# An attention and expert-choice FFN layer: query and key weights first, tokens only centred ahead of the projections, plain fp32 products, scores laid out by tile

## The chip, the cores and the metric

The kernel runs on the 8 cores of one Trainium2 chip. Each core takes one of the 8 sequences (256 tokens, 128 features) and works alone; nothing passes between cores. The metric is the device time of the slowest core, in microseconds. A core has five engines, each with its own queue of instructions that it works through in order: PE (TensorE, matmuls; its weight loads are listed as PEld), DVE (VectorE), ACT (ScalarE), POOL (GpSimd) and SP, which here only starts transfers. They wait for one another on semaphores.

## The reference, cut to what matters

```python
xn = (x - mean(x)) / sqrt(var(x) + 1e-5)            # per token
q = xn @ Wq.T ; k = xn @ Wk.T ; v = xn @ Wv.T       # 8 heads of 128
g = sigmoid(xn @ Wg.T + bg)
q = rms_norm(q) * gain ; k = rms_norm(k)            # per token and head
# four chunks of 64 tokens; inside a chunk:
y_in = softmax(mask(q @ k.T / sqrt(128))) @ v
# from chunk to chunk: state = state * exp(sum(log g)) + k.T @ v ; y_cross = q @ state
attn = (y_in + y_cross) @ Wo.T
# expert choice: each of 8 experts takes the 64 tokens with the highest probability
probs = softmax(xn @ gate_w) ; gates, m = top_k(probs.T, 64)
ffn = scatter_add(gates * (gelu(xn[m] @ w1) @ w2))  # as bf16
out = x + attn + ffn
```

## The kernel before, in words

Tokens lie in two tiles `t` of 128 rows, heads in two groups `g` of 4. Everything is issued by hand: each engine has one list of steps (`pe_steps`, `act_steps`, `dve_steps`, `pool_steps`), each step counts its engine's semaphore up by one, and a wait names the step it needs. No scheduler changes the order.

The stages of one core:

- Loads: SP starts `x`, then value weights of group 0 (`wv`, `wo`), a small tensor with gate weights and biases, the query and key weights of both groups (`wq`, `wk`), then the value weights of group 1. After the expert probabilities are known it writes them to DRAM (`probs_dram`), reads them back to all partitions (`probs_row`), and loads `w1` and `w2`.
- Front: DVE takes mean and variance, ACT and DVE the inverse root `rstd`, DVE the normalised tokens `xn`. PE turns them (`tokens_T`), and ACT and DVE copy them out as `xT` and as a high and a low part in fp32r (`xT_hl`). The query and key weights get the same high and low parts: ACT writes the high one (`weights_hi`), POOL subtracts (line 314).
- `project(g, t, w)`: one 128x512 product of tile `t` with the weights `w` ("q" or "k") of group `g`. Except for the first it is three fp32r products (high by high, low by high, high by low; `SPLIT`). `value_weights(g)` multiplies `Wv` by `Wo` ahead of time, head by head; `values_in(t, g)` is again three fp32r products (line 395).
- Norms: ACT squares a projection (`squares`, with DVE's `square_sums`; or `squares_accum`, which sums on ACT), ACT takes Ln and Exp (`rsqrt`), DVE makes one Newton step (`root`) and scales (`scale`). PE turns the scaled heads (`turn`), ACT copies them out (`turned`).
- Scores: `diag(g)` computes the four 64x64 chunks of each head (`DB`), chunk by partition half; `cross(g, n)` the products between chunks. DVE takes the maximum (`softmax_max`), ACT the exponentials (`exps`), DVE the inverse sums (`softmax_inverse`), POOL multiplies (`softmax_norm`, step `attn`), PE turns them (`turn_attn`), ACT copies them to `AT` (`attn_T`). `values_out(g, dst)` sums over heads into the output tile `dst`.
- Routing: DVE compares every token's probability with all others (`ranked`, 16 steps, needs `probs_row`), makes one-hots (`hot`), PE gathers tokens, `up`, gelu, `turn_hidden`, `down`. ACT scales the result into a high part (step `yh`), DVE makes the low one (`yl`), and 8 fp32r products of 256 columns scatter both parts back (line 600). ACT copies the low sum (`moe_l`), DVE adds, rounds and adds the residual (steps `moe`, `out0`, `res1`, `out1`).

Of the kernel before, what the change touches and what calls it, by code (L numbers as in the profile page):

```python
# [12 lines left out]
N_CORES = 8  # L13


def norm_attention_and_expert_choice_ffn_kernel(
    nc: bass.Bass,
    x: bass.AP,
    small: bass.AP,
# [9 lines left out]
    fp32 = mybir.dt.float32  # L29
# [8 lines left out]
    P, HT, D = x.shape  # L38
    T = HT * P
    H = wv.shape[1]  # L40
    E, F = w1.shape[1:]
# [13 lines left out]
    WARM_UP = 7  # L55
    assert P == D == 128 and HT == 2 and NG == 2 and T == 4 * C and PE_ == 2 and E == H

    def bc(ap, *shape):
# [3 lines left out]
    pe_steps = ["xT0", "xT1", "logits", "p00q", "p01q", "p00k", "p01k", "pT", "N0", "p10q", "decay", "p10k", "p11k", "N1",  # L62
# [4 lines left out]
    act_steps = ["ln_v", "rs", "wh_q0", "xT0", "xTh0", "wh_k0", "wh_q1", "wh_k1", "zexp", "gexp", "zln", "s00q", "s01q", "s00k",  # L67
# [4 lines left out]

    def root_steps(g, t):
# [3 lines left out]
    dve_steps = ["st0", "st1", "mv0", "mv1", "var", "nw1", "nw2", "rstd", "xn0", "xn1", "causalb", "xT1", "xTh1", "xTl", "slot",  # L77
                 "z", "gmax", "zn", "gsh", "za", "gsum", "ginv", "logg", "probs", "m00q", "m01q", "m00k", "m01k"]
    dve_steps += root_steps(0, 0) + ["n00q", "ra01", "n00k", "rb01", "rn01", "n01q", "ms10", "n01k"]
    dve_steps += root_steps(1, 0) + ["n10q", "n10k", "decay", "m11k"] + ranks[0:1] + ["N1"] + ranks[1:2]  # L80
    dve_steps += root_steps(1, 1) + ["max0", "n11q", "n11k"]
    dve_steps += ranks[2:6] + ["inv0"] + ranks[6:] + ["max1", "hot0", "hot1", "cw00", "cw01"]
    dve_steps += ["picked", "inv1", "cw10", "cw11", "gate0", "gate1", "hT0", "hT1", "hT2", "hT3",
                  "yl0", "yl1", "yl2", "yl3", "res0", "moe", "out0", "res1", "out1"]
    pool_steps = ["eps", "eps2", "ident0", "ident", "causal0", "causal1", "causal2", "later0", "later", "whole0", "whole", "slot_i",
                  "identb", "tie0"]
    pool_steps += ["tie1", "gain", "wl_q0", "wl_k0", "wl_q1", "wl_k1", "ms00", "ms01", "Nh0", "Nl0", "tie2", "AT0", "AT1",
                   "ms11", "Nh1", "Nl1", "attn0",
                   "xnh", "xnl", "part0", "part1", "left1", "part2", "left2", "part3", "attn1"]
# [3 lines left out]
    with ExitStack() as ctx:  # L93
# [7 lines left out]


        x_in = sb("x_in", [P, HT, D])
        small_in = sb("small_in", [P, H + E + H + 1])
        gates_w, bg_in, gain_in = small_in[:, 0:H + E], small_in[:, H + E:2 * H + E], small_in[:, 2 * H + E:]
        wqk_in = sb("wqk_in", [P, 2, H * P])
        wqk_hl = sb("wqk_hl", [P, 2, 2, H * P], fp32r)
# [881 lines left out]
```

## Time and profile before

| | us |
|---|---|
| runs shown | 60.32, 61.25, 62.64 (median 61.25) |
| profiled execution: span of the slowest core (core 4) | 58.8 |
| spans of the 8 cores | 55.8 to 58.8 |
| PE busy / DVE / ACT / POOL | 48.7 / 38.3 / 35.8 / 21.1 |

For the profiled execution the page gives the span, from a core's first instruction to its last; the runs shown give the device time, and their median lies 2.45 us above that span. All times below are from the start of the span. Busy time is not a limit by itself: PE is busy for 83% of the span, but what sets the end is found in the chain of waits.

### The profile page before, as it was taken

The page shows a single profiled execution, that of the slowest core. Times are in us where ns is not written, and L with a number is a line of the kernel's source. Part 1 is how long each engine was busy: PE and PEld are TensorE (multiplying, and loading weights), DVE is VectorE, ACT ScalarE, POOL GpSimd, SP SyncE. Part 2 cuts the span into 40 slices and gives each one's busy share as a digit, 9 for nine tenths or more (in the row PEclk, how much of TensorE's full clock was granted, in tenths as well). Part 3 has the DMA queues.
Part 4 walks back from the last instruction along what each step waited for, and adds up shares of the span by engine and source line. Part 5 has one row for each costly group of instructions (what it writes and reads, how often), then busy time and mean ns, then how long its engine had stood idle before and what let it go on. Part 6 is the DMA issues. An engine that isn't in the chain of part 4 may idle for free.

```text
span 58.8 us, 1206 instructions; the slowest of 8 cores (55.8 to 58.8 us)
## 1 busy us (share of the span) xinstructions
PE 48.7 (83%) x401; PEld 38.1 (65%) x403; DVE 38.3 (65%) x110; ACT 35.8 (61%) x124; POOL 21.1 (36%) x44
## 2 busy tenths in 40 slices
PE   0795069999989989893299989899999999999930
PEld 0793079657568777792288578888434467989920
DVE  0068108997999999599999999965604323634340
ACT  4330029507969999794699955999849972240200
POOL 4776017999028891058005976000700000000000
PEclk9999999999999999999985599999999999999999
DMA  0599899200000779899999999600000000000011
GB/s 0 109 49 272 225 385 379 106 0 0 0 6 0 142 114 176 332 382 312 324 290 276 290 349 360 245 17 0 0 0 0 0 0 11 0 0 0 0 45 45
DMA packets 3190, 7.70 MB, mean 131 GB/s; under 512 B 488, under 2 KB 880, under 8 KB 3184
## 3 DMA queue, kind: packets, MB, share of 16 engines
q1 hardware_dynamic: 3184, 7.62, 44.9%
q8 instruction: 3, 0.05, 0.3%
q14 instruction: 3, 0.02, 0.1%
HBM read 7.48 MB, written 0.14 MB: 130 GB/s over the span
## 4 chain that ended last, share of the span: by engine, by line
PE 45%; DMA 24%; DVE 15%; ACT 7%; issue 2%; SPq 1%; DVEq 0%
DMA probs_row<-probs_dram 12%; DMA wo_in<-wo_T 10%; PE bank L438 10%; PE bank L465 7%; PE bank L482 6%; PE bank L395 6%; PE bank L474 4%; ACT sq L622 3%; ACT AT L659 3%; DMA probs_dram<-probs_T 2%; DVE xT_hl L860 2%; PE bank L424 2%; DVE slot L862 2%; DVE zn L869 2%; PE bank L406 2%
## 5 line engine op out<-in xcount | busy, mean ns | idle before, releaser
L807 DVE SCALAR_TENSOR_TENSOR sq<-probs_row,probs,tie 128x256 bf16<-128x256 f32 x16 | 8.0, 554 | 0.6 <-DMA probs_row<-probs_dram 0.6
L374 PE MATMUL bank<-wqk_hl,xT_hl 128*128 128x512 f32 x21 | 7.3, 474 | 0.0
L395 PE MATMUL bank<-wvo_hl,xT_hl 128*128 128x512 f32 x12 | 4.8, 540 | 2.1 <-DVE qk L792 2.1
L938 DVE COPY hid_T<-bank 128x512 f32<-128x512 f32 x4 | 2.8, 692 | 5.7 <-PE bank L474 5.7
L438 PE MATMUL bank<-vS,AT 128*128 128x128 f32 x48 | 6.2, 279 | 0.2 <-ACT AT L659 0.2
L438 PEld LDWEIGHTS bank<-vS,AT 128*128 128x128 f32 x48 | 5.8, 191 | 0.6 <-ACT AT L659 0.3
L374 PEld LDWEIGHTS bank<-wqk_hl,xT_hl 128*128 128x128 f32 x21 | 4.3, 216 | 2.1 <-DVE xT_hl L860 0.5
L314 POOL TENSOR_TENSOR wqk_hl<-wqk_in,wqk_hl 128x512 fp32r<-128x512 f32 x4 | 5.2, 1298 | 1.3 <-ACT wqk_hl L617 1.1
L677 ACT ACTIVATE ex<-bank,neg_max 128x64 f32<-128x64 f32 x16 | 4.8, 325 | 1.3 <-DVE neg_max L813 1.3
L381 PE MATMUL bank<-wo_in,wv_in 128*128 128x128 f32 x16 | 3.3, 338 | 2.6 <-DMA wo_in<-wo_T 2.6
L792 DVE TENSOR_TENSOR qk<-bank,rn 128x512 f32<-128x512 f32 x8 | 5.3, 684 | 0.1
L281 POOL TENSOR_TENSOR attn<-ex,sinv 128x512 f32<-128x512 f32 x2 | 2.1, 1065 | 8.7 <-DVE sinv L818 5.0
L389 PE MATMUL bank<-ident,qk 128*128 128x128 f32 x32 | 4.7, 287 | 0.3 <-DVE qk L792 0.3
L490 PE MATMUL bank<-ident 128*128 128x128 f32 x14 | 3.4, 433 | 1.8 <-POOL ident L287 1.8
L617 ACT ACTIVATE wqk_hl<-wqk_in 128x512 fp32r<-128x512 f32 x4 | 2.4, 631 | 4.1 <-DMA wqk_in<-wq_T 4.1
L381 PEld LDWEIGHTS bank<-wo_in,wv_in 128*128 128x128 f32 x16 | 2.8, 242 | 3.0 <-issue 2.9
L395 PEld LDWEIGHTS bank<-wvo_hl,xT_hl 128*128 128x128 f32 x12 | 2.8, 260 | 2.7 <-DVE qk L792 2.2
L389 PEld LDWEIGHTS bank<-ident,qk 128*128 128x128 f32 x32 | 3.7, 144 | 1.1 <-DVE qk L792 0.8
L465 PE MATMUL bank<-w_in,picked 128*64 128x512 f32 x16 | 4.3, 618 | 0.0
L490 PEld LDWEIGHTS bank<-ident 128*128 128x128 f32 x14 | 3.1, 330 | 1.8 <-POOL ident L287 1.8
L482 PE MATMUL bank<-w_in,hid_T 128*64 128x128 f32 x64 | 3.9, 276 | 0.0
L659 ACT ACTIVATE AT<-bank 64x256 f32<-64x256 f32 x8 | 3.0, 378 | 1.3 <-PE bank L424 1.2
(135 smaller groups left out, 117.2 us busy)
## 6 DMA issues: line engine op xcount, KB each, us to landing
w_in<-w SPq DMA_DIRECT2D x8, 512.0 KB, 13.0
probs_row<-probs_dram SPq DMA_DIRECT2D x2, 512.0 KB, 7.3
wv_in<-wv SPq DMA_DIRECT2D x2, 256.0 KB, 5.8
wo_in<-wo_T SPq DMA_DIRECT2D x2, 256.0 KB, 6.2
wqk_in<-wq_T SPq DMA_DIRECT2D x2, 256.0 KB, 6.0
wqk_in<-wk_T SPq DMA_DIRECT2D x2, 256.0 KB, 6.2
x_in<-x SPq DMA_DIRECT2D x1, 128.0 KB, 2.3
out<-res_out SPq DMA_DIRECT2D x2, 64.0 KB, 1.6
```

Of the source, the lines that this page charges most:

```text
L314: done(f"wl_{name}{g}", pool.tensor_tensor(wqk_hl[:, w, 1, cols], wqk_in[:, w, cols], wqk_hl[:, w, 0, cols].bitcast(fp32), ALU.subtract))
L374: mm = pe.matmul(PJ[g][w][t][:, :], xT_hl[:, a, rows], wqk_hl[:, wi, b, cols], start=(n == 0), stop=(n == 2))
L381: mm = pe.matmul(N_B[g][:, h * P:(h + 1) * P], wv_in[:, G * g + h, :], wo_in[:, G * g + h, :], start=True, stop=True)
L389: mm = pe.transpose(T_B[g][w][t][:, h * P:(h + 1) * P], qk[:, g, t, "qk".index(w), h * P:(h + 1) * P], ident[:, :])
L395: mm = pe.matmul(V_B[t][g][:, :], xT_hl[:, a, t * P:(t + 1) * P], wvo_hl[:, b, g * GW:(g + 1) * GW], start=(n == 0), stop=(n == 2))
L438: mm = pe.matmul(OB[dst][:, 0:D], AT[:, g, h, blk, :], vS[:, src, g * G + h, :], start=(g == 0 and term == terms[0]), stop=(g == NG - 1 an ...
L465: mm = pe.matmul(UPB[i][j * K:(j + 1) * K, :], picked[:, e * K:(e + 1) * K], w1_in[:, e, :], start=True, stop=True)
L482: mm = pe.matmul(YB[i][j * K:(j + 1) * K, 0:D], hid_T[:, i, f, j * K:(j + 1) * K], w2_in[:, 2 * i + j, f, :], start=(f == 0), stop=(f == F ...
L490: pe.matmul(bank[4][:, 0:P], ident[:, :], ident[:, :], start=True, stop=True)
L677: ins = act.activation(ex[:, g, n, :], DB[g][:, n * C:(n + 1) * C], ACT.Exp, bias=neg_max[:, g, n:n + 1], accum_out=ssum[:, g, n:n + 1])
L792: dve.tensor_tensor(qk[:, g, t, w, :].rearrange("p (h d) -> p h d", h=G), PJ[g][name][t][:, :].rearrange("p (h d) -> p h d", h=G), bc(rn[: ...
L807: done(f"rank{e}{t}", dve.scalar_tensor_tensor(out=sq[:, t, e, :].bitcast(bf16), in0=probs_row[:, e, :], scalar=probs[:, t, e:e + 1], in1= ...
```

## The change

- SP loads `x` and the small tensor in one transfer (`xs`), then the query and key weights of both groups, then the value weights.
- DVE only centres the tokens ahead of PE (`xc`); the projections work on centred tokens. The epsilon of the root mean square is scaled by each token's variance instead (`ev`, `evh`, on POOL), the logits are multiplied by `rstd` (step `lg`), the values when they are copied (`values`). POOL makes `xn` later, for the gather alone.
- All products of the projections and values are plain fp32. The high and low parts and the steps that make them are gone (`weights_hi`, `wl_*`, `xTh`, `xTl`, `Nh`, `Nl`). The number of warm-up products ahead of the tokens is 5 instead of 7, and there are 1 and 2 more around the logits.
- Scores lie by tile on the partition halves; `cross` is split in `ends` and `cross`, and ACT copies in fewer, larger pieces. The sums of the exponentials go to PSUM.
- PE and DVE follow a new order: `turn_attn(0)` ahead of `diag(1)`; DVE makes the roots and scales of group 1 ahead of all ranks, and `inv0` after the eighth rank.
- The scatter is plain fp32 with 128 columns, behind eight products of `values_out`; `yl` and `moe_l` are gone.

```diff
-            load_values(0)
-            sp.dma_start(small_in[:, :], small).then_inc(load_s, 16)
             load_queries_keys(0)
             load_queries_keys(1)
+            load_values(0)
             load_values(1)
...
-                if (g, t, w) == (0, 0, "q"):
-
-                    pe.wait_ge(load_qk[g][wi], 16)
-                    mm = pe.matmul(PJ[g][w][t][:, :], xT[:, rows], wqk_in[:, wi, cols], start=True, stop=True)
-                else:
-                    pe.wait_ge(pool_step, pool_at[f"wl_{w}{g}"])
-                    for n, (a, b) in enumerate(SPLIT):
-                        mm = pe.matmul(PJ[g][w][t][:, :], xT_hl[:, a, rows], wqk_hl[:, wi, b, cols], start=(n == 0), stop=(n == 2))
-                done(f"p{g}{t}{w}", mm)
+                pe.wait_ge(load_qk[g][wi], 16)
+                done(f"p{g}{t}{w}", pe.matmul(PJ[g][w][t][:, :], xT[:, rows], wqk_in[:, wi, cols], start=True, stop=True))
...
+            def ends(g):
+                for h in range(G):
+                    for t in range(HT):
+                        o = t * P
+                        mm = pe.matmul(EB[g][t * C:(t + 1) * C, h * C:(h + 1) * C], kT[:, g, h, o:o + C],
+                                       qT[:, g, h, o + C:o + P], start=True, stop=True, skip_group_check=True)
+                done(f"ends{g}", mm)
+
+            def cross(g):
+                for h in range(G):
+                    mm = pe.matmul(XB[g][:, h * P:(h + 1) * P], kT[:, g, h, 0:P], qT[:, g, h, P:T], start=True, stop=True)
+                done(f"cross{g}", mm)
...
             for t in range(HT):
-                done(f"xn{t}", dve.tensor_scalar(xn[:, t, :], x_in[:, t, :], mv[:, t, 0:1], rstd[:, t:t + 1],
-                                                 ALU.subtract, ALU.mult))
...
+                after(f"mv{t}")
+                done(f"xc{t}", dve.tensor_scalar(xc[:, t, :], x_in[:, t, :], mv[:, t, 0:1], None, ALU.subtract))
```

PE in the middle of the program. Before, from the last scores of group 0 to the first outputs; L395 is `values_in`, L389 `turn`, L400 and L406 `diag`, L424 `turn_attn`, L416 to L418 `cross`, L438 `values_out`:

```order
L418 MATMUL bank<-qT,kT 64x64
L395 MATMUL bank<-wvo_hl,xT_hl 128x512 x3
L389 MATMUL bank<-ident,qk 128x128 x8
L395 MATMUL bank<-wvo_hl,xT_hl 128x512 x6
L400 MATMUL bank<-causal_b,ident_b 128x512
L406 MATMUL bank<-kT,qT 64x64 x16
L424 MATMUL bank<-ident,attn 128x128 x4
```

In the changed kernel, the same stretch; L361 is `values_in`, L356 `turn`, L392 `turn_attn`, L365 and L371 `diag`, L380 `ends`, L386 `cross`, L405 `values_out`:

```order
L386 MATMUL bank<-qT,kT 128x128 x4
L361 MATMUL bank<-wvo,xT 128x512
L356 MATMUL bank<-ident,qk 128x128 x8
L361 MATMUL bank<-wvo,xT 128x512
L356 MATMUL bank<-ident,qk 128x128 x8
L392 MATMUL bank<-ident,attn 128x128 x4
L365 MATMUL bank<-causal_b,ident_b 128x512
L371 MATMUL bank<-kT,qT 64x64 x16
L380 MATMUL bank<-qT,kT 64x64 x8
L386 MATMUL bank<-qT,kT 128x128 x4
L361 MATMUL bank<-wvo,xT 128x512 x2
L405 MATMUL bank<-vS,AT 128x128 x8
```

The turn of the attention of group 0 now stands ahead of the scores of group 1, and the values of group 1 stand behind them.

DVE in the same part of the program. Before, from the first rank to the inverse sums; L807 is a rank, L770, L779 and L781 the root, L813 the maximum, L792 `scale`, L818 the inverse sums:

```order
L807 SCALAR_TENSOR_TENSOR sq,rank<-probs_row,probs,tie 128x256
L770 TENSOR_TENSOR ra<-r 128x8
L779 TENSOR_TENSOR rb<-ra,ms 128x8
L781 SCALAR_TENSOR_TENSOR rn<-rb,r 128x8
L813 TENSOR_REDUCE neg_max<-bank 128x8
L792 TENSOR_TENSOR qk<-bank,rn 128x512 x2
L807 SCALAR_TENSOR_TENSOR sq,rank<-probs_row,probs,tie 128x256 x4
L818 RECIPROCAL sinv<-ssum 128x8
```

In the changed kernel; L752 is the maximum, L712, L718 and L720 the root, L731 `scale`, L746 a rank, L762 the cross weights, L757 the inverse sums:

```order
L752 TENSOR_REDUCE neg_max<-bank 128x8
L712 TENSOR_TENSOR ra<-r 128x8
L718 TENSOR_TENSOR rb<-ra,ms 128x8
L720 SCALAR_TENSOR_TENSOR rn<-rb,r 128x8
L731 TENSOR_TENSOR qk<-bank,rn 128x512 x2
L746 SCALAR_TENSOR_TENSOR sq,rank<-probs_row,probs,tie 128x256 x2
L762 TENSOR_TENSOR AT<-bank,decay 128x4x128
L746 SCALAR_TENSOR_TENSOR sq,rank<-probs_row,probs,tie 128x256 x6
L757 RECIPROCAL sinv<-bank 128x8
```

All roots and scales now stand ahead of the first rank, and eight ranks and the cross weights ahead of the inverse sums of group 0.

PE at the end of the program, before: L438 is `values_out` of group 1, L600 the scatter.

```order
L438 MATMUL bank<-vS,AT 128x128 x5
L600 MATMUL bank<-y_hl,onehot_T 128x256 x8
L438 MATMUL bank<-vS,AT 128x128 x7
```

And in the changed kernel:

```order
L405 MATMUL bank<-vS,AT 128x128 x8
L555 MATMUL bank<-y,onehot_T 128x128 x8
L405 MATMUL bank<-vS,AT 128x128 x4
```

Three more products of `values_out` now stand ahead of the scatter, whose eight products are 128 columns of plain fp32.

## Rows read from the trace of the kernel before

**Rows 1.** Spans and granted TensorE clock of the cores

```profile
core 4: 58.8 us, clock 0.971
core 6: 55.8 us, clock 1.000
```

**Rows 2.** Chain that ended last, core 4: start us, us, what

```profile
1.65 6.02 DMA wo_in<-wo_T
...
17.55 6.83 DMA probs_row<-probs_dram
...
28.41 0.61 DVE qk L792
...
37.43 2.05 PE bank L438 x16
...
56.48 0.29 DVE res_out L954
```

**Rows 3.** Timeline of PE, core 4, around the idle stretch

```profile
29.07 0.97 PE L395 MATMUL bank<-wvo_hl,xT_hl 128*128 128x512 f32 x3 [2.10 <-DVE qk L792]
```

**Rows 4.** Timelines of DVE and POOL, core 4, front

```profile
11.99 0.16 DVE L867 TENSOR_REDUCE gmax<-bank 128x2 f32<-128x16 f32 x1
12.10 1.22 DVE L869 TENSOR_SCALAR zn<-z 128x16 f32<-128x16 f32 x1
...
9.25 5.43 POOL L314 TENSOR_TENSOR wqk_hl<-wqk_in,wqk_hl 128x512 fp32r<-128x512 f32 x4 [1.05 <-ACT wqk_hl L617]
```

**Rows 5.** Timeline of PE, core 4, first half: start us, us, engine, line, operation

```profile
1.84 3.36 PE L490 MATMUL bank<-ident 128*128 128x128 f32 x14 [1.84 <-POOL ident L287]
...
9.65 0.87 PE L499 MATMUL bank<-small_in,xT 128*128 128x16 f32 x4
10.36 2.05 PE L370 MATMUL bank<-wqk_in,xT 128*128 128x512 f32 x2
...
14.86 0.38 PE L508 MATMUL bank<-ident,probs 128*8 128x128 f32 x2
...
16.77 1.88 PE L374 MATMUL bank<-wqk_hl,xT_hl 128*128 128x512 f32 x6
18.50 1.05 PE L381 MATMUL bank<-wo_in,wv_in 128*128 128x128 f32 x8
19.39 1.04 PE L389 MATMUL bank<-ident,qk 128*128 128x128 f32 x8
...
24.48 1.15 PE L406 MATMUL bank<-kT,qT 128*64 128x64 f32 x32
```

**Rows 6.** Landing of the two `wv` loads, core 4

```profile
DMA to landing us min/median/max: 5.1/5.8/6.5
```

**Rows 7.** Chain that ended last, core 6: first projection

```profile
9.14 1.89 PE bank L370 x2
```

**Rows 8.** Groups by line: products of `up`, pairs of 64 rows

```profile
L465 PE MATMUL bank<-w_in,picked 128*64 128x512 f32 x16 | 4.3, 618 | 0.0
```

**Rows 9.** Core 1's page: granted TensorE clock in 40 slices of 1.47 us, tenths

```profile
PEclk9999995555799999999955899999999999999999
```

**Rows 10.** Timelines of ACT, DVE and POOL, core 4, middle

```profile
28.45 0.32 ACT L677 ACTIVATE ex<-bank,neg_max 128x64 f32<-128x64 f32 x1 [1.32 <-DVE neg_max L813]
...
30.78 0.73 ACT L646 ACTIVATE qT<-bank,gain_c 128x512 f32<-128x512 f32 x1
...
34.16 0.48 DVE L807 SCALAR_TENSOR_TENSOR sq<-probs_row,probs,tie 128x256 bf16<-128x256 f32 x1
...
36.60 0.68 DVE L813 TENSOR_REDUCE neg_max<-bank 128x8 f32<-128x512 f32 x1
...
31.52 1.09 POOL L281 TENSOR_TENSOR attn<-ex,sinv 128x512 f32<-128x512 f32 x1 [3.72 <-ACT qT L646]
```

**Rows 11.** Timelines of PE and DVE, core 4, end

```profile
52.48 1.38 PE L438 MATMUL bank<-vS,AT 128*128 128x128 f32 x10
53.62 1.19 PE L600 MATMUL bank<-y_hl,onehot_T 128*128 128x256 f32 x8
```

More of the change, by code:

```diff
@@ L81, in norm_attention_and_expert_choice_ffn_kernel @@
[L81 to L86, printed above, removed]
@@ new lines, in norm_attention_and_expert_choice_ffn_kernel @@
+    dve_steps += root_steps(0, 0) + ["n00q", "ra01", "n00k", "rb01", "rn01", "n01q", "n01k", "decay", "m10k"]
+    dve_steps += root_steps(1, 0) + ["n10q", "n10k", "m11k"] + ["max0"] + root_steps(1, 1) + ["n11k", "n11q"]
+    dve_steps += ranks[0:2] + ["cw0"] + ranks[2:8] + ["inv0"] + ranks[8:] + ["max1", "hot0", "hot1", "cw1"]
+    dve_steps += ["picked", "inv1", "gate0", "gate1", "hT0", "hT1", "hT2", "hT3", "moe", "res0", "out0", "res1", "out1"]
+    pool_steps = ["ident0", "ident", "eps", "causal0", "causal1", "causal2", "later0", "later", "whole0", "whole", "gain",
+                  "slot_i", "ev", "evh", "identb", "tie0", "tie1", "tie2", "ms00", "ms01", "AT0", "AT1", "xn0", "xn1", "xnh", "xnl",
+                  "ms10", "ms11", "part0", "part1", "left1", "part2", "left2", "part3", "attn0", "attn1"]
@@ L338, in _ @@
-            value_weights_hi(1)
-            value_weights_lo(1)
-            softmax_norm(0)
+            pool.wait_ge(dve_step, dve_at["rstd"])
+            for t in range(HT):
+                done(f"xn{t}", pool.tensor_scalar(xn[:, t, :], xc[:, t, :], rstd[:, t:t + 1], 0.0, ALU.mult, ALU.add))
             done("xnh", pool.tensor_copy(xn_h[:, :, :], xn[:, :, :]))
             done("xnl", pool.tensor_tensor(xn_l[:, :, :], xn[:, :, :], xn_h[:, :, :], ALU.subtract))
+            mean_squares(1, 0)
@@ L538, in _ @@
             diag(0)
-            cross(0, 0)
-            pe.wait_ge(dve_step, dve_at["N1"])
-            cross(0, 1)
-            pe.wait_ge(dve_step, dve_at["n11q"])
+            ends(0)
+            cross(0)
+            pe.wait_ge(act_step, act_at["N1"])
+            values_in(0, 0)
+            turn(1, 0, "q")
+            turn(1, 0, "k")
+            pe.wait_ge(act_step, act_at["V00"])
             values_in(1, 0)
-            pe.wait_ge(dve_step, dve_at["n11k"])
+            turn(1, 1, "k")
             turn(1, 1, "q")
-            pe.wait_ge(act_step, act_at["V00"])
-            turn(1, 1, "k")
-            pe.wait_ge(act_step, act_at["T10k"])
-            pe.wait_ge(pool_step, pool_at["Nl1"])
+            pe.wait_ge(dve_step, dve_at["cw0"])
+            turn_attn(0)
+            pe.wait_ge(act_step, act_at["T11q"])
+            diag(1)
+            ends(1)
+            cross(1)
             values_in(0, 1)
+            pe.wait_ge(act_step, act_at["V10"])
             values_in(1, 1)
-            pe.wait_ge(act_step, act_at["T11k"])
-            pe.wait_ge(act_step, act_at["exp0"])
-            diag(1)
-            turn_attn(0)
-            pe.wait_ge(act_step, act_at["V10"])
-            cross(1, 0)
-            pe.wait_ge(act_step, act_at["V01"])
-            cross(1, 1)
             done("O00", values_out(0, 0))
@@ L836, in _ @@
                 done(f"mv{t}", dve.bn_aggr(mv[:, t, :], stats[:, t, :]))
-            after("mv1")
+            for t in range(HT):
+                after(f"mv{t}")
+                done(f"xc{t}", dve.tensor_scalar(xc[:, t, :], x_in[:, t, :], mv[:, t, 0:1], None, ALU.subtract))
             done("var", dve.tensor_scalar(var[:, :], mv[:, :, 1], LN_EPS, None, ALU.add))
```

434 lines of the change are left out of this document (183 added, 251 removed), and 15 rows, old and new, of tables (act_steps, pe_steps).

## The prediction

> **What bounds the kernel now.** I read the spans of the cores first: the slowest, core 4, takes 58.8 us, the fastest, core 6, 55.8 us, with a full granted clock [rows 1]. So 3 us of the metric are bad luck of one core, and a reader should ask of each part whether it removes luck or work. Then the chain that ended last, on core 4 [rows 2]. Its first large piece is the wait for the value weights, which land at 7.67 us. Then comes a front of small steps on DVE and ACT up to the store of the probabilities, then 6.83 us of reading them back. DVE's first rank waits for that, and the roots of group 1 stand behind that rank, so PE sits idle for 2.10 us before 29.07 [rows 3]. From 37.43, where the output products begin, nearly everything is PE, until the last add begins at 56.48 [rows 2]; the span ends 2.27 us later. From 37.43 on, then, each microsecond on PE is one of the result, and before that the question is which engine is late.
>
> **Part 1, the front.** The old front is held by loads, by the high and low parts, and by the clock. POOL subtracts for 5.43 us from 9.25 on [rows 4], and while it does so a DVE step of 16 columns (`zn`) takes 1.22 us where its neighbour `gmax`, which reads from PSUM, takes 0.16 [rows 4]. The Trainium skill ("SBUF — State Buffer", Who interferes with whom) states a rule for this: a DVE instruction with two SBUF inputs or in a two-port mode waits for the whole GpSimd instruction. The trace agrees with that rule for `zn`. In the changed kernel those subtractions are gone.
>
> New front: tokens land at about 3.1, statistics end at 4.0, two centring steps take it to 4.7, PE's second turn ends at 4.95. DVE copies it behind the root of the variance, at 5.6; the logits take 0.87 at the low clock [rows 5], to 6.4. Two warm-up products (3.36 us for seven, 0.48 each [rows 5]) end at 7.3. The first projection needs `wq`, now second in the queue, where `wv` landed 5.1 us after its issue at 1.18, at 6.3 [rows 6]; `wk` comes where `wo` was, at 7.7. Neither holds PE.
>
> The cost of one plain projection: 1.89 us at the low clock [rows 7]. At the full clock no row shows one. A pair of 64-row products of 512 columns takes 4.3/8, or 0.54 us for each product, 1.08 for a pair [rows 8], the upper bound; half of the slow 1.89 is 0.95; four products of 128 columns, the same number of columns, take half of 2.05, or 1.03 [rows 2]. Three fp32r products take 1.88/2, or 0.94 [rows 5]. I take 0.95. With eleven such products in all, each could be 0.1 dearer or cheaper, so plus or minus 1.1 us where PE is the limit throughout. In short, removing the parts buys no PE time at full clock; at the low clock the plain product is dearer.
>
> The clock: on core 4 the first projection ran at the low level of the two, 1.2 GHz, after an idle stretch from 5.2 to 7.8 [rows 5]; on core 1 the granted clock stood at full until 8.8 us and was at half until about 15 [rows 9]. In the changed kernel PE is nearly without a pause from 1.84 on, so I take the first projection as partly slow (1.5 us) and the rest at full clock: three projections end at 10.7. The old PE stood at 14.86 with four projections and three quarters of `N0` behind it [rows 5], 1.75 us of work more. The lead is 14.86 - 10.7 - 1.75 = 2.4 us.
>
> **Part 2, PE to the end of the turns.** The work is of the same size: a product of 128 columns costs 0.26, a group of four 1.05, a turn of four 0.52 [rows 5], `diag` 1.15, of which 16 small products take 0.92. `ends` has eight of those, 0.46, and `cross` four full ones, 1.03: 1.49 in place of twelve mixed ones from 25.5 to 27.0. Walking the new queue from 10.7: turn of probabilities 0.2, four projections 3.8, decay 0.4, `N0` 1.05, four turns 2.1, `p11q` 0.95, `N1` 1.05, `diag`, `ends`, `cross` 2.65, `V00` and `V10` 1.9, four turns 2.1, sum 16.2, with 0.2 of waits for ACT's first turned copy: PE is through with `T11q` at 27.0. On the way DVE and ACT keep up: `n00q` is ready at 14.3, asked for at 16.1; `n11q` at 25.4, asked for at 26.5. This uses DVE 0.6 for a scale or sum [rows 2] and ACT 0.5 for a copy or square. The probabilities leave 5 us earlier and the rows of them are in by 20; the first rank comes at 25.4. So the 6.83 us read leaves the chain.
>
> **Part 3, the new wait.** PE's next step is `turn_attn(0)`, moved ahead of `diag(1)`. Behind it are queued the scores, `cross` and values of group 1. It needs the exponentials, the inverse sums and POOL's product. ACT: `l11` waits for DVE's last sum at 22.9, then Ln, Exp, `ends`, `V00` take it to 24.6, the eight exponentials 2.33 (from 28.45 to 30.78, [rows 10]) to 26.9. DVE: maximum, root, two scales end at 25.3; then stand two ranks, the cross weights and six ranks ahead of `inv0`. A rank costs 0.41 (six from 34.16 to 36.60, [rows 10]), so 8 x 0.41 + 0.6 = 3.9, and `inv0` ends at 29.3. POOL's product takes 1.09 [rows 10]: 30.4. PE idles from 27.0 to 30.4, 3.4 us, where it idled 2.1. What the order gave (2.4) is partly handed back: 1.3. ACT's turned copies end at 29.5, so `diag(1)` alone could have begun then.
>
> Then 0.6 for the turn, 2.65 for the scores, 1.9 for two values: outputs begin at 35.6, against 37.43 [rows 2]. But there is the clock. Core 1 fell to half at about 29.5, at the same gap [rows 9]; core 4's mean of 0.971 is 3.4 us at half in 58.8; core 6 kept full [rows 1]. The Trainium skill ("TensorE: Matmul & The Clock Gate", HAM oscillation) states the rule that gaps of idle PE bring the clock down again. It speaks against this change, whose gap is longer. Leaving the page aside, with two of three cores down at the shorter gap I expect at 3.4 us the drop on most cores, so surely on the slowest. A core with 3.4 us at half loses 1.7 if all of it is work, and less by what of it is the gap; I take 1.0, and keep 0 to 1.7 for the range. Outputs begin at 36.6, 0.8 before the old.
>
> **Part 4, the end.** From the first output product to the last `down` the old PE had no wait worth naming, 37.43 to 52.55, 15.1 us, and the new list has the same pieces. Ranks, one-hots and the second attention are in time (the one-hots at 35.1, asked for at 38.6). The scatter: eight fp32r products of 256 columns took about 0.95 (1.19 with the end of the last, [rows 11]); eight plain ones of 128 columns 8 x 0.256 = 2.05. The old order had five output products ahead and seven behind, 3.07 in all with 0.95 between; the new one has eight ahead (2.05), 2.05 for the scatter, and then DVE's cast (0.4) and two adds that the last add waits for, 1.2 in all with the gaps, longer than the four products behind it (1.03). The last add starts 2.05 + 2.05 + 1.2 = 5.3 after the last `down`; the old one 56.48 - 52.55 = 3.93. That is 1.35 slower, with nothing to hide it.
>
> **The sum.** 36.6 + 15.1 + 5.3 + 2.27 = 59.3 us of span against 58.8: 0.5 slower. Set on the median, which lies 2.45 above that span, 61.25 + 0.5 = 61.75; I forecast 61.8. A difference under 2% can't be told from none for this kernel.
>
> **Rivals.** (a) *The clock holds and the gap is small*: faster. If PE's clock is up before the first projection (0.45) and stays up over the gap (1.0), and the products come at the low bound on the part of the queue that leads to the turns (six, 0.6), the time is 61.8 - 2.05 = 59.7. For it: core 6 kept the full clock over the same place [rows 1]. Against it: the gap is longer now. (b) *The front is slow*: slower. If the pieces of work with short pauses from 1.84 to 7.3 don't bring the clock up, as on core 1 from 8.8 us, the first projections cost 1.89 each. If that lasts until 13 us PE loses about 2.1 us (half of the 4.3 from 8.7 on), and nothing downstream has slack for it: 63.9. It decides from the moment where two projections are slow. For it: cores 4 and 6 were both slow in their first projection [rows 5, 7]. Against: core 4 had a pause of 2.6 us just ahead, from 5.2 to 7.8, and the new queue has none over 0.4. (c) *DVE is later than its sum*: POOL's small steps on the parts stand beside the roots at 23 to 25, and [rows 4] show what a DVE step pays beside POOL's; `inv0` slips by 0.5, a second half-clock stretch costs 0.5: 62.8. (d) The spread of luck goes with the loads, since nothing waits for them: all cores end alike. That takes no time off core 4 beyond the sum, but makes the median closer to the low end; inside the forecast's own range of 60.5 to 62.4.
>
> **Chances.** Forecast with (d) 0.42, (a) 0.24, (b) 0.18, (c) 0.16. Faster by over 2% (under 60.0): most of (a), 0.23. Slower by over 2% (over 62.5): (b), (c) and a little of the forecast, 0.34. The same: 0.43. The range goes from 59.6, (a), to 63.7, just short of (b), with the product bounds of 1.1 inside.
>
> **What would show it.** Logits' chain: probabilities near 8.3 us, first projection at 7.3, the turn of probabilities at 10.7. PE idle before `turn_attn(0)` for 3.4 us with the inverse sums as releaser, then a half clock. Scatter to last add 3.2 us. Wrong would be: a PE that waits for `wq`, a plain projection over 1.1 at full clock, ACT rather than DVE as the last before POOL's product, or a gap under 2 us.

## The result: 64.39 us, slower by 6%, and the profile after

| | before | after |
|---|---|---|
| median of the runs | 60.36 us (6 runs, 60.26 to 62.64) | 64.39 us (6 runs, 63.90 to 66.77) |
| ratio, 95% interval | | 1.060 [1.046, 1.075] |
| profiled execution: its own time, span of the slowest core | span 58.8 | 63.98, span 62.2 (core 3) |
| spans of the 8 cores | 55.8 to 58.8 | 58.2 to 62.2 |

The forecast was 61.8 us with a range of 59.6 to 63.7: it missed, on the slow side, and by a little more than the numbers show, since it was set on a median of 61.25. The ratios here and below leave out the executions that ran clearly longer than the others of their kernel (two of the six above, at 66.75 and 66.77 us; in experiment 4 seven of ten, at 64.1 to 67.3 us, so that the median of all its ten is 65.22; fewer in the others), and none is given where too few are left.

First the spans and granted clocks of the changed kernel's cores, to set beside [rows 1]:

```profile
core 0: 61.0 us, clock 0.938
...
core 3: 62.2 us, clock 0.973
core 4: 58.5 us, clock 0.971
...
core 7: 58.2 us, clock 0.971
```

Before, four of the eight cores (2, 3, 5 and 6) had a granted clock of 1.000; now none has. Two cores, 4 and 7, are 2.5 us and more ahead of the rest. The front tells them apart. PE's timeline of core 3 (start, length, what, idle time before it and what ended it), to set beside [rows 5]:

```profile
4.98 0.69 PE L338 MATMUL bank<-ident,xc 128*128 128x128 f32 x2 [0.95 <-DVE xc L775]
...
6.34 1.00 PE L464 MATMUL bank<-xs_in,xT 128*128 128x16 f32 x4 [0.24 <-issue]
...
8.18 4.89 PE L343 MATMUL bank<-wqk_in,xT 128*128 128x512 f32 x6
12.90 0.38 PE L472 MATMUL bank<-ident,probs 128*8 128x128 f32 x2
```

and of core 4 of the same execution:

```profile
6.64 2.74 PE L343 MATMUL bank<-wqk_in,xT 128*128 128x512 f32 x6
9.22 0.38 PE L472 MATMUL bank<-ident,probs 128*8 128x128 f32 x2
9.44 1.88 PE L343 MATMUL bank<-wqk_in,xT 128*128 128x512 f32 x4
```

The trace lists a plain product twice, so x6 are three projections. On core 4 they take 2.74 us, or 0.86 from one start to the next (1.88 for two, with the end of the last). On core 3 the same three take 4.89. The pause of 0.95 in core 3's first line is not what tells slow cores from fast ones, as core 6 shows, where the warm-up products (1.52 to 4.02) were followed by the turn of the tokens without a pause:

```profile
4.00 0.69 PE L338 MATMUL bank<-ident,xc 128*128 128x128 f32 x2
...
7.21 3.94 PE L343 MATMUL bank<-wqk_in,xT 128*128 128x512 f32 x6
```

The stretches by window (busy time of PE, its instructions, the granted clock, DMA share, GB/s) show a catch, core 3:

```profile
8.20:12.90 4.70, 4.70 (x8) 1.00 0.43 142
12.90:29.00 16.10, 15.52 (x126) 1.00 0.74 207
29.00:33.00 4.00, 0.11 (x2) 1.00 1.02 306
33.00:39.50 6.50, 6.50 (x65) 0.74 0.29 115
```

In the first line the granted clock reads 1.00 while a projection takes 1.6 us. The mean granted clock therefore did not show the slow front; only the lengths of like products did. The Trainium skill ("TensorE: Matmul & The Clock Gate", Seeing it yourself) warns not to trust each record of the clock; these lines agree.

Then the middle. The chain that ended last, core 3, to set beside [rows 2] and [rows 10]:

```profile
0.74 3.27 DMA xs_in<-xs
...
27.63 0.81 DVE sq L746 x4
28.43 0.60 DVE AT L762
29.04 2.44 DVE sq L746 x12
31.47 0.13 DVE sinv L757
...
31.77 1.09 POOL attn L278
```

L746 are the ranks, L757 the inverse sums, L278 POOL's product of the attention. They hold PE, whose timeline goes on so:

```profile
32.99 1.09 PE L392 MATMUL bank<-ident,attn 128*128 128x128 f32 x4 [3.89 <-POOL attn L278]
...
34.43 1.98 PE L371 MATMUL bank<-kT,qT 128*64 128x64 f32 x32
...
39.56 1.95 PE L405 MATMUL bank<-vS,AT 128*128 128x128 f32 x16
```

3.89 us of idle time stand where 2.10 stood [rows 3]. Behind them the turn of the attention takes 1.09, where such a turn took 0.60 in experiment 1 on the same core, and the 16 small score products 1.98, against 1.15 in [rows 5]; from 32.99 to 36.20 the granted clock is 0.50, that is 1.2 GHz. The page's row of granted clocks shows the hole; all 8 cores have one at this place:

```profile
PEclk9999999999999999999996589999999999999999
```

At the end, the chain from the last `down` on, to set beside [rows 11] and the last add of [rows 2]:

```profile
54.58 1.98 PE bank L405 x16
56.56 1.80 PE bank L555 x16
58.38 0.42 DVE moe L865
...
59.57 0.29 DVE res_out L873
```

From the first output product after `down` to the last add it is 4.99 us, against 3.93.

### The profile page after: what moved, and what is told of

Read it like the earlier page. It is cut to its first block, busy times and chain, and to the rows that moved or that the text cites. A ratio compares the mean times of both kernels' runs of the same rounds, so it can differ in the third digit from the quotient of the medians.

```text
span 62.2 us, 1168 instructions; the slowest of 8 cores (58.2 to 62.2 us)
## 1 busy us (share of the span) xinstructions
PE 52.0 (84%) x402; PEld 37.3 (60%) x402; DVE 30.4 (49%) x101; ACT 32.7 (53%) x111; POOL 13.0 (21%) x40
## 4 chain that ended last, share of the span: by engine, by line
PE 64%; DVE 16%; DMA 5%; ACT 5%; issue 3%; POOL 2%; POOLq 0%; ACTq 0%
PE bank L343 15%; PE bank L405 7%; PE bank L432 6%; PE bank L449 6%; DMA xs_in<-xs 5%; DVE sq L746 5%; PE bank L441 3%; DVE qk L731 3%; PE bank L371 3%; PE bank L555 3%; PE bank L361 3%; PE bank L392 3%; PE bank L334 2%; ACT qT L594 2%; POOL attn L278 2%
## 5 line engine op out<-in xcount | busy, mean ns | idle before, releaser
L343 PE MATMUL bank<-wqk_in,xT 128*128 128x512 f32 x16 | 9.9, 751 | 0.4 <-ACT qT L594 0.4
L746 DVE SCALAR_TENSOR_TENSOR sq<-probs_row,probs,tie 128x256 bf16<-128x256 f32 x16 | 7.4, 525 | 0.0
L405 PEld LDWEIGHTS bank<-vS,AT 128*128 128x128 f32 x48 | 5.8, 192 | 0.8 <-issue 0.7
L405 PE MATMUL bank<-vS,AT 128*128 128x128 f32 x48 | 6.1, 277 | 0.0
L343 PEld LDWEIGHTS bank<-wqk_in,xT 128*128 128x128 f32 x16 | 3.6, 245 | 3.7 <-issue 3.0
L334 PE MATMUL bank<-ident 128*128 128x128 f32 x16 | 4.3, 440 | 1.5 <-POOL ident L282 1.5
L738 DVE TENSOR_REDUCE ssq<-sq 128x4 f32<-128x512 f32 x5 | 3.4, 683 | 4.0 <-ACT sq L572 4.0
L731 DVE TENSOR_TENSOR qk<-bank,rn 128x512 f32<-128x512 f32 x8 | 5.2, 686 | 0.1
L278 POOL TENSOR_TENSOR attn<-ex,sinv 128x512 f32<-128x512 f32 x2 | 2.1, 1060 | 15.1 <-DVE sinv L757 15.1
L392 PE MATMUL bank<-ident,attn 128*128 128x128 f32 x8 | 1.7, 357 | 3.9 <-POOL attn L278 3.9
L356 PEld LDWEIGHTS bank<-ident,qk 128*128 128x128 f32 x32 | 3.7, 141 | 1.6 <-issue 1.3
L361 PE MATMUL bank<-wvo,xT 128*128 128x512 f32 x8 | 4.0, 606 | 0.2 <-ACT vS L600 0.2
L356 PE MATMUL bank<-ident,qk 128*128 128x128 f32 x32 | 4.2, 273 | 0.0
L392 PEld LDWEIGHTS bank<-ident,attn 128*128 128x128 f32 x8 | 1.1, 178 | 4.9 <-DVE sq L746 4.1
L579 ACT ACTIVATE junk<-bank 128x128 bf16<-128x128 f32 x12 | 3.1, 277 | 1.3 <-PE bank L343 1.3
L572 ACT ACTIVATE sq<-bank 128x512 f32<-128x512 f32 x5 | 3.0, 593 | 1.5 <-PE bank L343 1.5
L625 ACT ACTIVATION_READ_ACCUMULATOR ex<-bank,neg_max 128x1 f32 x16 | 3.7, 236 | 0.0
```

What stands on the lines that cost most here:

```text
L334: pe.matmul(bank[0][:, 0:P], ident[:, :], ident[:, :], start=True, stop=True)
L343: done(f"p{g}{t}{w}", pe.matmul(PJ[g][w][t][:, :], xT[:, rows], wqk_in[:, wi, cols], start=True, stop=True))
L356: mm = pe.transpose(PJ[g][w][t][:, h * P:(h + 1) * P], qk[:, g, t, "qk".index(w), h * P:(h + 1) * P], ident[:, :])
L361: done(f"V{t}{g}", pe.matmul(V_B[t][g][:, :], xT[:, t * P:(t + 1) * P], wvo[:, g * GW:(g + 1) * GW], start=True, stop=True))
L392: mm = pe.transpose(AB[g][:, h * P:(h + 1) * P], attn[:, g, h * 2:(h + 1) * 2, :].rearrange("p c s -> p (c s)"), ident[:, :])
L405: mm = pe.matmul(OB[dst], AT[:, g, h, blk, :], vS[:, src, g * G + h, :], start=(g == 0 and term == terms[0]), stop=(g == NG - 1 and term = ...
```

## The experiments

Twelve kernels, in three lots; those of a lot ran on one chip and share the runs of the kernel before. "Ratio" is always to the kernel before, whose own value is 1 and the changed kernel's 1.060.

**1. The turn of the attention behind the scores.**

```diff
-            pe.wait_ge(dve_step, dve_at["cw0"])
-            turn_attn(0)
             pe.wait_ge(act_step, act_at["T11q"])
             diag(1)
             ends(1)
             cross(1)
             values_in(0, 1)
+            pe.wait_ge(dve_step, dve_at["cw0"])
+            turn_attn(0)
```

> The changed kernel with one thing undone: PE's turn_attn(0) stands behind the scores, cross and first values of group 1, as the kernel before had it (near enough), and DVE's order is untouched. Theory (the moved turn makes the wait): in the changed kernel PE idles 3.9 us on core 3 until 33.0, then turns for 1.1 at half clock, and only then starts diag(1), at 34.1. ACT's last turned copy ends at 31.9, so diag(1) can begin 2.2 us earlier; the gap is then still 2.8 us and the half clock stays. Expected 62.2 to 62.8 us against 64.4. Rival (the gap costs by the clock alone): with the gap above 2 us all cores still fall to half, and the gain is under 1 us: 63.5 or more. Rival (the turn was never what PE waited for): no change.

Measured: 63.52 us, ratio 1.040 [1.032, 1.048]: a gain of 0.9 us, where 1.6 to 2.2 were expected. It is small, since a second wait stood behind the first. PE of core 3:

```profile
31.07 0.39 PE L365 MATMUL bank<-causal_b,ident_b 128*128 128x512 bf16 x1 [2.83 <-ACT qT L594]
31.39 1.97 PE L371 MATMUL bank<-kT,qT 128*64 128x64 f32 x32
```

ACT's turned copies of group 1 stand behind its exponentials, and they are late by 2.83 us. The half clock stays. The scores of group 1 begin 2.8 us earlier (31.07 for 33.87), but the first output product, at 38.21, only 1.35 us earlier: the turn now stands behind the scores (0.43), a wait of 0.42 for its copy follows it, and the half clock falls on more of the score products (0.6).

**2. The inverse sums earlier.** `inv0` behind the third rank instead of the eighth.

```diff
-            ranked(2, 8)
-            softmax_inverse(0)
-            ranked(8, E * HT)
+            ranked(2, 3)
+            softmax_inverse(0)
+            ranked(3, E * HT)
```

> The changed kernel with DVE's inverse sums of group 0 behind the third rank instead of the eighth; PE's order is untouched. Theory (five ranks, 2.0 us, stand between the end of the exponentials and the turn): the exponentials end at 28.9 on core 3, the inverse would end at 29.5, POOL's product at 30.7, the turn would begin near 30.8 instead of 33.0, but diag(1) then waits for ACT's copy until 31.9: 2.2 us earlier than 34.1. Expected 62.0 to 62.6 us against 64.4. Rival (POOL or ACT is the one that is late): gain under 0.5 us.

Measured: 61.91 us, ratio 1.015 [1.007, 1.022]; the gap on core 3 is 1.86:

```profile
30.61 0.63 PE L392 MATMUL bank<-ident,attn 128*128 128x128 f32 x4 [1.86 <-POOL attn L278]
31.59 0.39 PE L365 MATMUL bank<-causal_b,ident_b 128*128 128x512 bf16 x1 [0.34 <-ACT qT L594]
31.91 1.59 PE L371 MATMUL bank<-kT,qT 128*64 128x64 f32 x32
```

The gap is 2.03 us shorter for five ranks of 0.41: they were on the path one for one. It is 1.86 or 1.85 on all eight cores, and the clock falls on seven of them; core 4 keeps 1.000 with the same gap and has the shortest span, 55.4. From the turn to the first output product it takes 5.56 us, the other seven 7.00 to 7.11. So the half clock by itself costs 1.5 us here, at one length of the gap.

**3. The loads apart.** Tokens and small tensor as two transfers.

```diff
-            sp.dma_start(xs_in[:, :], xs).then_inc(load_x, 16)
+            sp.dma_start(xs_in[:, 0:HT * D], xs[:, 0:HT * D]).then_inc(load_x, 16)
+            sp.dma_start(xs_in[:, HT * D:], xs[:, HT * D:]).then_inc(load_s, 16)
```

> The changed kernel with the tokens loaded by a transfer of their own and the gate weights and biases by a second one right behind, from the same array. Theory (the joint transfer lands later): tokens landed 3.27 us after their issue on core 3 against 2.3 in the kernel before; alone they land at 2.3 to 2.6, and the front starts 0.3 to 0.9 us earlier: 63.6 to 64.1 us against 64.4. Rival (the landing is late because the query and key weights behind it compete, as the value weights did not, or by chance of the core): the landing stays at 2.4 to 3.3 and the time the same.

Measured: 63.83 us, ratio 1.043 [1.026, 1.060]. The interval overlaps the changed kernel's, so the price isn't settled; statistics start at 3.2 to 3.5 us on all cores instead of 3.0 to 4.0. The front was slow on all eight cores (the three projections take 3.96 to 5.32 us), though no core had more than 0.37 us of idle PE ahead of the centred tokens.

**4. More warm-up products.** `WARM_UP` (5, 1, 2) becomes (7, 2, 2).

> The changed kernel with 7, 2 and 2 warm-up products instead of 5, 1 and 2, so that PE has no pause between 1.5 us and the first turn of the tokens (it had 0.95 us on core 3) and a shorter one before the logits. Theory (pauses in the first 7 us leave the clock at its low level through the first projections): six of eight cores had all or most of the first three projections slow, 3.7 to 4.9 us against 2.7 on the two that were fast; with the pauses filled most cores take about 2.8, the gain on the slowest core is 1.0 to 1.8 us, less 0.3 of added products: 63.0 to 63.8 against 64.4. Rival (the level rises at a time that the pauses don't move): the same number of cores slow, time the same or 0.3 longer.

Measured: 61.26 to 61.44 us in three of ten runs, ratio 1.003 [0.996, 1.010] by these three. All eight cores take 2.74 to 2.84 us for the three projections. PE's timeline of core 4, the slowest, with a span of 59.6:

```profile
6.57 2.74 PE L343 MATMUL bank<-wqk_in,xT 128*128 128x512 f32 x6
9.14 0.38 PE L472 MATMUL bank<-ident,probs 128*8 128x128 f32 x2
```

The gap of 3.89 and the half clock behind it are as they were. So the slow front of the changed kernel is worth 3 us by itself, in the three runs that the ratio rests on.

**5. Experiments 2 and 4 together.**

> The changed kernel with two edits of the runs before at once: the inverse sums of group 0 behind the third rank, and 7, 2 and 2 warm-up products. Theory (two separate costs, a slow clock in the first projections and a wait for the inverse sums): the gains add, 3.5 to 5.7% by the warm-up and 4.3% by the rank order, so 0.95 to 0.97 of the kernel before. Rival (both only lengthen or shorten the same slack, since the wait follows from the end of the front): no better than the better one of them alone, 1.00.

Measured: 65.47 us, ratio 1.082 [1.075, 1.089]. A plain miss: two gains of 2.5 and 3 us add up to a loss. The windows of core 6, the slowest, say why:

```profile
6.00:12.00 6.00, 6.00 (x21) 0.99 0.83 291
12.00:20.00 8.00, 7.69 (x38) 0.81 0.67 147
...
30.00:40.00 10.00, 9.60 (x82) 0.71 0.37 148
40.00:60.00 20.00, 20.00 (x163) 0.81 0.00 1
```

From about 12 us on the granted clock is 0.81 of full, on all eight cores, to the end. Eight output products take 2.30 where they took 1.95 to 2.05. The half clock still came on top of it on four of the eight cores, behind a gap of 1.32 us.

**6. The same with the loads apart and the old scatter.**

> The run above (early inverse sums, 7, 2 and 2 warm-up products) with the tokens loaded alone, and with the end of the kernel before: y in a high and a low part in fp32r, one output product of tile 1 ahead of the scatter and seven behind, scatter products of 256 columns. Theory (the plain scatter costs 1.1 us: 4.99 us from the last down product to the last add against 3.93): 1.0 to 1.1 us under the run above, plus 0 to 0.5 for the tokens; 0.93 to 0.955 of the kernel before. Rival (the end is hidden behind something else, or the low parts on DVE wait): under 0.4 us.

Measured: 64.5 us (64.22 to 64.54) against 60.73, a miss too; only the step from experiment 5, 1.0 us less, is as expected. Again 0.81 on all cores, here core 2:

```profile
PEclk9999999988888888888755788888888888888887
```

**7. The kernel before with 12 warm-up products instead of 7.**

> The kernel before with 12 warm-up products instead of 7, so that PE works until about 7.6 us, where it waited for the value weights from 5.2 on. Theory (pauses in the first microseconds keep the clock low in the first projections, in both kernels): the three first projections run at full clock on most cores, 1 to 2 us earlier at the turn of the probabilities, but these also wait for the logits' small steps beside POOL's subtractions, so the gain is 0.3 to 1.5 us: 0.975 to 0.995. Rival (the clock was low for another reason, or the front is held by POOL and DVE alone): the same within 0.3 us, or slower by the products that now stand ahead of the value weights.

Measured: 61.04 us (60.29 to 61.82) against 60.73: no difference to be told. That is the rival. The first projection is fast on seven cores, but behind it PE waits for parts of the weights (0.2 us) and for the probabilities on DVE (1.2 us on five cores), so an earlier clock has little to speed up there.

**8. The kernel before with plain products.** Projections and values in plain fp32, no high and low parts; order, loads, warm-up and scatter as before.

```diff
-                for n, (a, b) in enumerate(SPLIT):
-                    mm = pe.matmul(V_B[t][g][:, :], xT_hl[:, a, t * P:(t + 1) * P], wvo_hl[:, b, g * GW:(g + 1) * GW],
-                                   start=(n == 0), stop=(n == 2))
+                mm = pe.matmul(V_B[t][g][:, :], xT[:, t * P:(t + 1) * P], wvo[:, g * GW:(g + 1) * GW], start=True, stop=True)
```

> The kernel before with one part of the change alone: all projections and values as single plain fp32 products, without the high and low parts and the ACT, POOL and DVE steps that make them. Load order, warm-up, order of PE and DVE and the scatter are those of before. Theory (at full clock a plain product is 0.86 to 0.95 us against 0.94, and DVE no longer stands beside POOL's subtractions): the logits' chain is 3 us shorter, PE then is what waits for nothing in the front except weights, and the slow clock makes each plain product 1.7 to 1.9 us against 1.28: 0 to 2 us faster, 0.97 to 1.00. Rival (plain products are what made the change slow): slower by over 2%.

Measured: 58.23 us, ratio 0.963 [0.959, 0.967]. So the plain products are not what made the change slow; by themselves they gain. The granted clock is 1.000 on all cores of the profiled execution. The idle time of [rows 3] shrank from 2.10 to 0.86 (0.30 to 0.86 on the eight cores), and behind it the values of group 1 stand between the turns and the scores (core 2):

```profile
27.43 1.13 PE L378 MATMUL bank<-wvo,xT 128*128 128x512 f32 x2 [0.86 <-DVE qk L767]
28.39 1.04 PE L373 MATMUL bank<-ident,qk 128*128 128x128 f32 x8
29.26 1.88 PE L378 MATMUL bank<-wvo,xT 128*128 128x512 f32 x4
```

**9. The changed kernel with the old scatter.** High and low part, `yl` and `moe_l` back, three output products fewer ahead of it.

```diff
-                    mm = pe.matmul(SB[:, t, :], onehot_T[:, b, t * P:(t + 1) * P], y[:, b, :],
-                                   start=(b == 0 and t == 0), stop=(b == NB - 1), skip_group_check=True)
+                    mm = pe.matmul(SB[:, t, :, :].rearrange("p n d -> p (n d)"), onehot_T[:, b, t * P:(t + 1) * P],
+                                   y_hl[:, b, :, :].rearrange("p n d -> p (n d)"), start=(b == 0), stop=(b == NB - 1))
```

> The changed kernel with the end of the kernel before: high and low part of the expert output, eight fp32r products of 256 columns for the scatter, the low sum copied by ACT. Theory: the plain scatter is on the path to the last add, and from the last down to the last add it took 4.99 us against 3.93, so about 1.06 us come off: 63.3 us against the changed kernel's 64.4, last down to last add at 3.9 to 4.0. Rival: the products behind the scatter and DVE's adds hide the difference, then 64.2 to 64.6. A second rival: the parts delay PE at the scatter (ACT and DVE each take four more steps on the path), then 64.8.

Measured: 63.22 us, ratio 1.038 [1.029, 1.047], 1.2 us less than the changed kernel. On core 6, whose last add begins at 58.46, the end is:

```profile
54.47 1.38 PE L406 MATMUL bank<-vS,AT 128*128 128x128 f32 x10
55.61 1.19 PE L556 MATMUL bank<-y_hl,onehot_T 128*128 128x256 f32 x8
56.63 1.72 PE L406 MATMUL bank<-vS,AT 128*128 128x128 f32 x14
```

3.99 us from the first of these rows to the last add, as in the kernel before, where the same rows give 4.00 (52.48 to 56.48, [rows 11, 2]). The chain, by which the kernel before has 3.93 and the changed one 4.99, gives 3.92.

**10. The changed kernel without the gap.** The experiment that decides: the two waits of experiment 1 are both moved under work.

```diff
-            exps(0)
             turned(1, 0, "q")
             turned(1, 0, "k")
             values(1, 0)
             turned(1, 1, "k")
             turned(1, 1, "q")
-            attn_T(0)
+            exps(0)
             cross_ends(1)
             values(0, 1)
+            attn_T(0)
             values(1, 1)
```

with PE's order of experiment 1.

> The changed kernel with two steps moved: ACT's exponentials of group 0 stand behind its turned copies of group 1, and PE's turn of the attention of group 0 stands between the two value products of group 1, behind the scores. Nothing is left out. So PE waits before the scores of group 1 only for a turned copy, some 0.5 to 0.9 us instead of 3.9. Theory (the long gap brings both its own length and the half clock): the granted clock stays full on most cores between 27 and 37 us, the outputs begin at about 36 on the slowest core instead of 39.6, time 60.5 to 61.2 us. Rival 1 (the half clock comes at that place in any case, by the shape of the work): a third of the stretch slow again, 62 to 62.5. Rival 2 (DVE or POOL is late with the attention, so that the gap only moves behind the scores): 62.5 to 63.5.

Measured: 60.71 us, ratio 0.994 [0.988, 1.001]. Core 6, the slowest:

```profile
29.40 0.39 PE L365 MATMUL bank<-causal_b,ident_b 128*128 128x512 bf16 x1 [0.97 <-ACT qT L594]
29.72 1.15 PE L371 MATMUL bank<-kT,qT 128*64 128x64 f32 x32
...
35.15 2.05 PE L405 MATMUL bank<-vS,AT 128*128 128x128 f32 x16 [0.54 <-ACT AT L608]
```

The 16 small products take 1.15 again, outputs begin at 35.15 instead of 39.56, and the clock holds everywhere:

```profile
PEclk9999999999999999999999999999999999999999
```

Its mean is 0.999 or 1.000 on all eight cores, though the first three projections are slow on all of them (3.7 to 4.8 us). A change of order alone, three steps moved and nothing left out, takes back the whole loss. It also takes PE's idle time at this place below that of the kernel before (0.97 and 0.54 against 2.10), so it removes more than the change had added.

**11. The same with the loads apart and the old scatter.**

> The kernel without the gap, and with tokens and the small tensor as two transfers, and with the scatter of the kernel before; warm-up as in the changed kernel. If the three prices add up (3.6 for the gap, 0.4 for the loads, 1.06 for the scatter): 64.4 - 5.1 = 59.3 us, that is 0.97 to 0.98 of the kernel before. If the granted clock drops to the level near 0.81 on all cores as in the two kernels with more warm-up products, it is 62 to 64; the front is still at the low clock on most cores here, which by that theory keeps it away.

Measured: 59.40 us, ratio 0.970 [0.959, 0.981]. The prices add up, and no 0.81 came. From the last `down` to the last add it is 3.92 us by the chain, against 4.98 in experiment 10.

**12. Experiment 8 with 12 warm-up products.**

> The kernel before with plain fp32 projections and values (as in the experiment that took 58.23), with 12 warm-up products instead of 7. Theory A: the granted clock of 0.81 comes with cores that are at full clock early and then hardly pause, whatever the kernel; the first projections here are then fast on most cores (1.0 instead of 1.9) and the clock falls to near 0.81 from some point on, spans of 58 to 61 and time 60 to 63. Theory B: that level belongs to the order of the changed kernel; then the faster front gives 0.5 to 1 us, time 57.3 to 58.3. If the front stays held by loads and DVE as with 12 products in the kernel before: 58.0 to 58.5 with a clock of 1.0.

Measured: 56.38 us, ratio 0.926 [0.917, 0.934], the fastest of all. Four projections take 3.68 to 3.70 us on every core, the clock is 1.000 everywhere. On core 0, the slowest, a load now holds them:

```profile
8.32 0.59 PE L481 MATMUL bank<-small_in,xT 128*128 128x16 f32 x4
10.44 3.70 PE L358 MATMUL bank<-wqk_in,xT 128*128 128x512 f32 x8 [1.53 <-DMA wqk_in<-wq_T]
```

The same 12 products that were worth nothing in experiment 7 are worth 1.9 us here, beyond the 0.5 to 1 expected. (Experiments 8 and 12 ran in different lots; by the ratios it is 2.2 us.) Here the projections wait neither for parts of the weights nor for DVE, only on cores 0, 2 and 5 for a load. The theory that a fast front and few pauses bring the 0.81 in any kernel falls.

## Why the prediction was wrong, step by step

The forecast's span was 59.3, the trace has 62.2 on core 3. The prediction added 2.45 us to come from the span to the time; in the profiled execution of the changed kernel it is 1.8 (63.98 - 62.2), so 0.7 us of the miss is hidden by luck. By its own marks:

| stretch | predicted | trace | difference |
|---|---|---|---|
| to the turn of the probabilities | 10.7 | 12.90 | +2.2 |
| from there to the end of `T11q` | 16.3 | 16.2 | -0.1 |
| idle before `turn_attn(0)` | 3.4 | 3.89 | +0.5 |
| turn to first output product | 6.2 | 6.57 | +0.4 |
| to the last `down` | 15.1 | 15.02 | -0.1 |
| last `down` to last add | 5.3 | 4.99 | -0.3 |
| last add to the end | 2.27 | 2.63 | +0.4 |

**The step that failed is the clock of the front** (part 1): "the first projection as partly slow (1.5 us) and the rest at full clock", with three projections ending at 10.7. On six of eight cores more of them were slow, 3.7 to 4.9 us in place of 2.74. On core 3 the three took 4.7 us from start to start, where 3.4 were forecast: 1.3 of the 2.2 us. Their lengths differ from core to core in one execution, and the result is the slowest of eight, so the slow case is the one to forecast. Rival (b), with its price of 2.1, had this mechanism and 63.9 us; it got 0.18. The argument against it, that the queue had no pause over 0.4, fails twice. Core 3 had a pause of 0.95 before the centred tokens; and cores 0 and 6, without a pause there, were slow as well, while of cores 4 and 5, with the same 0.3, one was fast and one slow. More warm-up products made the front fast on all eight cores (experiments 4 and 12); what decides it core by core with fewer stays open. Experiment 4 shows the price of the slow front against one that is fast throughout, 3 us; there the probabilities are turned at 9.14 to 10.06, so the forecast of 10.7 was itself not that of a fast front.

The other 0.9 of the 2.2 us is a second miss in part 1: tokens were to land at 3.1 and landed at 4.01 on core 3 (statistics begin at 3.0 to 3.7 on seven cores). Experiment 3 narrowed this spread, but its price lies within the intervals, so how much of it is the shared transfer stays open. Without the 2.2 us of the front the time would lie near 62.2 us, inside the forecast's range.

**The plain projection's size** was 0.95; it is 0.86 at full clock. Part 1 concluded that removing the parts buys no PE time. That is nearly so on PE, but it is no account of their worth: experiment 8 gains 3.7% over the kernel before, in part by the 1.2 us less idle time at the place of [rows 3]. The steps that make the parts cost other engines' time, which part 1 saw in [rows 4] and gave no price.

**Part 2 was right** to 0.1 us, on 16 us.

**Part 3 had the mechanism right and two sizes low.** The releaser was POOL's product behind the inverse sums, behind eight ranks, as predicted. The gap was 3.89 for 3.4; 0.3 of the difference is the two steps from DVE to POOL and from POOL to PE (31.60 to 31.77 and 32.85 to 32.99), which the sum put at nothing. The half clock came on all cores and cost 1.4 on core 3 rather than 1.0: outputs begin 6.57 us after the turn, and 5.15 by the same pieces at full clock (0.6 + 2.65 + 1.9). On the eight cores it is 6.4 to 7.7 us, a cost of 1.2 to 2.5, so the slowest core had a cheap case. The prediction went by three cores, of which two had dropped at the shorter gap; of all eight, three had (idle for 1.87 to 2.14 us), five had not (1.52 to 1.92). The wait that stands next, ACT's turned copies, part 3 had placed 2.5 us behind the end of the turns (29.5 - 27.0); experiment 1 measured 2.83. What it did not draw from this is that moving the turn back alone gives little.

**Part 4 was right**, 5.3 for 4.99, and experiments 9 and 11 confirm that the plain scatter costs some 1.1 us: 3.92 by the chain in both with the old one, and 1.2 us of time in experiment 9.

**Rivals.** (a), the held clock and small gap, is in part what experiment 10 built, by another order and with the front still slow: 60.7 us, against its 59.7. (c), ranks and roots delayed by POOL's small steps, explains at most the 0.5 us of the gap.

**Where the 4.0 us went.** Without the gap the loss is gone (3.7, experiment 10), and with the old scatter and the loads apart too the kernel is 1.5 to 1.8 us faster than before (experiment 11). The waits of the new order in the middle, with the half clock behind them, are the largest piece: 1.8 us more of idle time than on core 4 before, and the half clock on eight cores for three. The scatter adds 1.1, and the plain products take about 2.2 off (experiment 8). These prices were measured from different kernels and need not add up to 4.0. The slow front costs 3 (experiment 4), but the kernel before had slow projections too [rows 5, 7], so it is a part of the error of the forecast rather than of the difference of the kernels. How much the new order of the loads, the centred tokens, the new layout of the scores and the earlier probabilities give by themselves no run here isolates.

## What to carry to other kernels

Before a step is moved ahead in one queue, list for it every releaser and the place of each in its own queue, and then ask what is second latest: here the turn waited behind eight ranks, and one step behind it ACT's copies waited behind the exponentials. Price an idle stretch of PE by its length plus the slow products behind it, and on eight cores take the slowest front as the forecast. Judge the clock by the length of like products, not by the mean of the granted clock alone. And after each gain measure the combination, since two gains did not add up in experiment 5.

## What the runs showed of the hardware

- **The half clock and the gap.** At this place in the queue, in the profiled executions: with 3.89 us of idle PE the clock fell on 8 of 8 cores (changed kernel), with 2.83 on 8 of 8 (experiment 1), with 1.86 on 7 of 8 (experiment 2). In the kernel before it fell with 1.87, 2.10 and 2.14 and held on five cores with 1.52 to 1.92. In experiment 5, at 0.81, it fell on 4 of 8 with 1.32. With 0.97 (experiment 10) and with 0.30 to 0.86 (experiment 8) it fell on none. Between 1.3 and 1.9 us the same idle time went both ways; all this is one kernel family.
- **A third clock level.** In the profiled executions of experiments 5 and 6 the granted clock was 0.81 on all eight cores, from 6 to 12 us on. The changed kernel, with slow fronts on six cores and longer gaps, did not show it in its profile, nor did those of experiments 4, 10, 11 and 12, of which 12 had the faster front and the shortest time. In single executions pairs of cores have a mean near it: 0.85 on two cores in one of six of the changed kernel, 0.81 to 0.85 on two or four cores in five of ten of experiment 4, 0.83 to 0.85 on four in one of five of experiment 9, 0.84 to 0.85 on two in two of eleven of experiment 10. The Trainium skill ("TensorE: Matmul & The Clock Gate", Seeing it yourself) states a limiter at 13/16 of the clock once three cores of a die run dense matmuls. The level of 0.81 agrees with it; by that rule experiment 12, with all eight cores at work and a clock of 1.000, would have shown it too, and did not. The chip of the lot by itself is not the cause: experiments 7 and 8 ran on the chip of 5 and 6, and their cores had a mean of 0.94 to 1.00. Whether it is the order or the front, or both, stays open.
- **DVE beside POOL.** With the subtractions gone, the step `zn` takes 0.27 us, where it took 1.22 [rows 4]. One rank that ran beside POOL's product took 1.25 instead of 0.48. DVE's timeline of the changed kernel, core 3:

```profile
7.89 0.27 DVE L799 TENSOR_SCALAR zn<-z 128x16 f32<-128x16 f32 x1
...
30.98 0.48 DVE L746 SCALAR_TENSOR_TENSOR sq<-probs_row,probs,tie 128x256 bf16<-128x256 f32 x1
...
31.87 1.25 DVE L746 SCALAR_TENSOR_TENSOR sq<-probs_row,probs,tie 128x256 bf16<-128x256 f32 x1
```
